# One buffer instead of two for the compacted squared norms of an attention layer

## The edit

n2c had a buffer for each of the two groups; now both groups write and read the same one. VectorE's write of a group therefore waits for the refinement of the group just before it, and no longer for that of the group before the previous one. The instructions, their sizes and their order on each engine are the same.

```diff
-        n2c = sb("n2c", [P, 2, 2, 8])
+        n2c = sb("n2c", [P, 2, 8])
...
-                s2, K = n2c[:, g, :, :].rearrange("p r h -> p (r h)"), (t * 2 + g) * 8
+                s2, K = n2c[:, :, :].rearrange("p r h -> p (r h)"), (t * 2 + g) * 8
...
-                    nc.gpsimd.tensor_tensor(rn[:, r * 8:r * 8 + 8], n2c[:, j // 2, r, :], half_neg[:, 0:8], ALU.pow).then_inc(refined, 4)
+                    nc.gpsimd.tensor_tensor(rn[:, r * 8:r * 8 + 8], n2c[:, r, :], half_neg[:, 0:8], ALU.pow).then_inc(refined, 4)
...
-                nc.scalar.activation(rn0[:, g, :], n2c[:, g, :, :].rearrange("p r h -> p (r h)").bitcast(mybir.dt.int32), ACT.Exp,
+                nc.scalar.activation(rn0[:, g, :], n2c[:, :, :].rearrange("p r h -> p (r h)").bitcast(mybir.dt.int32), ACT.Exp,
...
-                at_least(eng, refined, (t * 2 + j // 2) * 8 - 8)
-                nc.vector.tensor_reduce(n2c[:, j // 2, r, :], n2[:, r, :, :], AX.X, ALU.max).then_inc(n2c_ready, 1)
+                at_least(eng, refined, (t * 2 + j // 2) * 8)
+                nc.vector.tensor_reduce(n2c[:, r, :], n2[:, r, :, :], AX.X, ALU.max).then_inc(n2c_ready, 1)
```

## What the kernel has to compute

```python
def l2norm(t):
    return t / jnp.maximum(jnp.linalg.norm(t, axis=-1, keepdims=True), 1e-12)
...
def attn_layer(x, Wqkv, qs, ksc, Wo):
    b, n, _ = x.shape
    qkv = x @ Wqkv
    q, k, v = jnp.split(qkv, 3, -1)
    sh = lambda t: t.reshape(b, n, HEADS, DIM_HEAD).transpose(0, 2, 1, 3)
    q, k, v = (sh(q), sh(k), sh(v))
    q = l2norm(q) * qs
    k = l2norm(k) * ksc
    ...
    q = q * cos * scale + rotate_half(q) * sin * scale
    inv = 1.0 / scale
    k = k * cos * inv + rotate_half(k) * sin * inv
    out = local_attention(q, k, v)
    out = out.transpose(0, 2, 1, 3).reshape(b, n, INNER)
    return out @ Wo
...
for i in range(DEPTH):
    x = attn_layer(shift_tokens(x), Wqkv[i], q_scale[i], k_scale[i], Wo[i]) + x
    x = ffn_layer(shift_tokens(x), ln_g[i], ln_b[i], W1[i], b1[i], W2[i], b2[i]) + x
```

## Where the time went without the edit

| | |
|---|---|
| median of 3 runs | 1978.99 us (1970.81 to 1980.45) |
| the profiled execution | 1980.45 us |
| its span | 1978.6 us |
| TensorE matmuls busy | 1787.3 us (90%) |
| ScalarE busy | 1493.9 us (76%) |
| VectorE busy | 1460.4 us (74%) |
| GpSimd busy | 1405.9 us (71%) |
| chain that ended last | PE 37%, issue 22%, POOL 17%, DVE 9%, ACT 3% |
| costliest group | L394, the rotary sum on POOL: 384 of 1279 ns, 490.8 us |

### Profiler output for the unedited kernel

One profiled execution on the slowest core, in us unless ns is written; L12 is line 12 of the kernel. 1 busy time (PEld: TensorE's weight loads), 2 busy tenths in 40 slices (PEclk: granted clock), 3 DMA queues, 4 the chain that ended last, 5 costly groups with the idle time before them and its releaser, 6 DMA issues.

```text
span 1978.6 us, 93984 instructions
## 1 busy us (share of the span) xinstructions
PE 1787.3 (90%) x33712; PEld 1334.3 (67%) x33712; DVE 1460.4 (74%) x4213; ACT 1493.9 (76%) x5600; POOL 1405.9 (71%) x2347
## 2 busy tenths in 40 slices
PE   7996999978999977999977999978999989999977
PEld 4664777755777754777754777764777764777763
DVE  6886878847888846888856888846888857778856
ACT  6874888865888864888864888864888865888863
POOL 4326888856888855888855888855888856888841
PEclk9996999989999989999988999989999989999989
DMA  3002223213222212322312322212323211223210
GB/s 130 14 12 76 67 69 79 66 36 87 69 73 73 68 34 79 76 67 69 79 37 69 76 73 65 73 39 58 87 69 80 65 48 39 70 69 79 65 46 22
DMA packets 135291, 126.20 MB, mean 64 GB/s; under 512 B 18096, under 2 KB 133136, under 8 KB 134160
## 3 DMA queue, kind: packets, MB, share of 16 engines
q1 hardware_dynamic: 135056, 123.06, 24.4%
HBM read 19.85 MB, written 1.05 MB: 11 GB/s over the span
## 4 chain that ended last, share of the span: by engine, by line
PE 37%; issue 22%; POOL 17%; DVE 9%; ACT 3%; POOLq 2%; DVEq 1%; ACTq 0%
PE bank L1379 6%; POOL tsum L394 6%; DVE ts_ L954 4%; PE bank L1358 4%; PE bank L1317 4%; POOL w_nat L423 4%; PE bank L1365 3%; PE bank L1360 3%; PE bank L1359 3%; PE bank L1325 3%; PE bank L1451 2%; PE bank L1453 2%; PE bank L1344 2%; PE bank L1464 2%; POOL rn L445 2%
## 5 line engine op out<-in xcount | busy, mean ns | idle before, releaser
L394 POOL TENSOR_TENSOR tsum<-tc_,ts_ 128x512 f32<-128x512 f32 x384 | 490.8, 1279 | 96.8 <-DVE ts_ L954 76.4
L605 ACT ACTIVATE prob<-bank,nmax 128x64 f32<-128x64 f32 x1536 | 465.6, 331 | 46.0 <-DVE nmax L903 45.6
L423 POOL TENSOR_TENSOR w_nat<-tsum,rn 128x512 f32<-128x512 f32 x384 | 397.0, 1044 | 19.7 <-POOL tsum L394 5.3
L945 DVE TENSOR_REDUCE n<-nat 128x8 f32<-128x512 f32 x384 | 262.5, 683 | 197.8 <-ACT nat L622 193.8
L622 ACT ACTIVATE nat<-bank 128x512 f32<-128x512 f32 x384 | 239.2, 624 | 153.0 <-PE bank L1360 151.9
L605 ACT ACTIVATION_READ_ACCUMULATOR prob<-bank,nmax 128x1 f32 x1536 | 344.5, 224 | 0.0
L1358 PE MATMUL bank<-w_hi,xs 128*128 128x512 f32 x576 | 279.5, 485 | 53.7 <-DVE ts_ L954 51.3
L954 DVE TENSOR_TENSOR ts_<-bank,ropeL 128x256 f32<-128x256 f32 x768 | 286.6, 415 | 0.0
L949 DVE TENSOR_TENSOR tc_<-bank,ropeL 128x512 f32<-128x512 f32 x384 | 261.5, 681 | 0.0
L1365 PE MATMUL bank<-idf,w_nat 128*128 128x128 f32 x1536 | 241.3, 280 | 12.0 <-POOL w_nat L423 10.6
L1360 PE MATMUL bank<-w_hi,xs_lo 128*128 128x512 f32 x576 | 232.0, 403 | 0.0
(11 more groups left out here) (137 smaller groups left out, 3499.4 us busy)
## 6 DMA issues: line engine op xcount, KB each, us to landing
vspace<-v_nat SPq DMA_DIRECT2D x576, 128.0 KB
vspace<-v_nat SPq DMA_DIRECT2D x382, 64.0 KB, 2.0
nat<-w_qkv SPq DMA_DIRECT2D x5, 1536.0 KB, 7.0
wo<-w_o SPq DMA_DIRECT2D x6, 512.0 KB, 4.0
w<-w SPq DMA_DIRECT2D x6, 341.0 KB, 3.0
shared<-w_qkv SPq DMA_DIRECT2D x1, 1536.0 KB, 11.1
w<-w SPq DMA_DIRECT2D x6, 192.0 KB, 3.0
x_nat<-x SPq DMA_DIRECT2D x4, 256.0 KB, 3.5
```

What stands on the lines that cost most here:

```text
L394: nc.gpsimd.tensor_tensor(tsum[:, r, :], tc_[:, r, :], ts_[:, r, :], ALU.add).then_inc(sum_ready, 1)
L423: nc.gpsimd.tensor_tensor(w_nat[:, r, :].rearrange("p (h d) -> p h d", d=D), tsum[:, r, :].rearrange("p (h d) -> p h d", d=D), rn[:, r * 8 ...
L605: last = nc.scalar.activation(probs[:, slot * SEEN:(slot + 1) * SEEN], SB[b][:, i * SEEN:(i + 1) * SEEN], ACT.Exp, bias=nmax[:, p, 8 * G + ...
L945: nc.vector.tensor_reduce(n2[:, r, :, 0], sq[:, r, :].rearrange(heads3, d=D), AX.X, ALU.add).then_inc(n2_ready, 1)
```

## Measured

Run time went up by 1.7%.

The changed kernel took 2007.18 us (2006.48 to 2012.51), the kernel before 1975.3 us on the same occasions (1970.81 to 1980.45). The ratio is 1.0167 with a 95% interval of 1.0131 to 1.0202: about 32 us slower. In the last three experiments two of the ten runs of the kernel before took 6819.93 and 7270.32 us; they are in its median of 1977.54 us there (1976.98 without them) and not in the ratios.

What follows compares the result with a forecast made beforehand. TensorE, with the VectorE work it triggers, was taken to bound a tile. The new loop, 0.08 + 1.07 + 0.08 + 10.54 + 3.57 = 15.34 us against 14.97, added 31 to 38 us: 2012 us, range 1991 to 2024.

Steps and rivals of the forecast that it cites:

- the stall: VectorE, due to write n2c for the second head group at 918.16, waits until refinement ends at 919.22: 1.06 us.
- Its loop: From refinement's end through n2c, o_nat, transpose and the next tile's second sum to refinement's end again: 15.34 us a tile.
- two estimates of 0.08 us for signalling between engines: Estimated signalling from refinement's end to VectorE's start, and from o_nat's end to TensorE's transpose: 0.08 us each.
- the tile before at 14.97 us: Steady tile of the kernel before, average of 15.24 and 14.70 us between starts of GpSimd's second rotary sum.
- the loss at 0.37 to 0.45 a tile: Added time per steady tile, from the new loop of 15.34 us against 14.97: 0.37 to 0.45 us.
- the forecast of 31 to 38 us: Added time in the whole kernel: the loss per tile over 14 steady tiles in each of 6 layers.
- The even loss: The same loss, 0.37 to 0.45 us, was counted for each of the 14 steady tiles in each layer.
- The layer starts: Beginnings of the 6 layers, outside the steady tiles: claimed to have slack; no size was given.
- the wait of the first group: VectorE's write of n2c for the other head group: its wait for refinement was claimed to be met already.
- The prediction's rival: VectorE's 1.59 us idle behind o_nat absorbs the stall if transposes can slip: 1981 us; within half a per cent, chance 0.09.
- One step: Steady attention tile of the kernel before: bounded by TensorE together with the VectorE work it triggers, 14.97 us on average.

Runs made afterwards that it cites:

- the last three experiments: One small GpSimd step more: in the first group's refinement, changed kernel, 2038.39 us; in the second group's, changed kernel, 2011.64 us; in the first group's, kernel before, 1993.38 us.

## Review

### Why the prediction was right, and where it was not

The prediction was 2012 us, within 1991 to 2024, and the changed kernel took 2007.18 us, 1.67% more than the kernel before.

The cause is a wait that closes a loop. With one buffer, VectorE may write the compacted norm of a tile's third piece only when GpSimd has finished refining the first two. VectorE reaches that write about 1 us too early and stands still (87.0 us in 92 times), and the next large work in its queue is the two products that make o_nat, the divided attention output, for which TensorE then waits: 47.6 us in all against 9.9 before. With the new order imposed on this group's writes alone, and both buffers kept, the kernel took 2007.64 us, as much as the changed kernel (2007.18); with it imposed on the other group's writes alone it took 1977.64 us against 1976.63. With the one buffer kept and the write merely moved behind o_nat in VectorE's queue it took 1976.79 us: the loss was gone.

The prediction said that the stall repeats in every tile instead of being paid once, because the refinement itself follows the delayed work. Its loop runs from the end of the refinement to n2c, o_nat, the transpose, the output projection, the residual, the rotary products, the second sum and the refinement again, and it put this at 15.34 us. One tile of the trace after has 0.03 us from the refinement's end to n2c, 921.93 - 920.81 = 1.12 to the end of o_nat, 0.14 to the transpose, 932.55 - 922.07 = 10.48 to the second sum and 920.78 - 917.22 = 3.56 to the refinement's end: 15.33. The mean tile is 15.27. And the loop answers as a loop does: one more step of 0.37 us in this refinement made the mean tile 0.37 us longer (15.64) and the kernel 2038.39 us, while the same step in the other group's refinement left it at 2011.64.

The prediction's sum held two estimates of 0.08 us for signalling between engines, with no row behind them. They were each off and by luck made up for each other: GpSimd's end to VectorE's start took 0.03, VectorE's end to TensorE's start 0.14. The Trainium skill, Perfetto Trace Analysis, section DVE / Act Engine Instruction, says that an instruction's reported end is the moment its last bytes are acknowledged and that the semaphore has to propagate after it. The trace agrees that there is a gap behind the end, of 0.14 us in this pair of engines.

The prediction took the tile before at 14.97 us and the loss at 0.37 to 0.45 a tile; the upper figure was not worked out. The mean over the layers was 14.915 and the loss 15.273 - 14.915 = 0.358. Over the 13 intervals between tiles in each of 6 layers this is 27.9 us in the traces, so the forecast of 31 to 38 us was a few us too high, also because it counted 14 tiles a layer. The even loss was an average too: it read the stall, 1.06 us, from one tile of the shorter kind, and that kind lost 0.52 us (14.70 to 15.22), where the longer kind, with a write only 0.69 us too early, lost 0.15 (15.24 to 15.39). The timed difference of 32 us agrees with both, as its interval reaches from 26 to 40 us. The layer starts were said to have slack, and the rest of the program from the first residual to the last indeed took 561.6 us against 562.2.

The prediction said that the wait of the first group is met already. It is: imposed alone, it cost VectorE 0.5 us in the whole kernel.

The prediction's rival was that the 1.59 us of idle time behind o_nat on VectorE would swallow the stall, if the transpose could slip without moving the output projection. VectorE's own queue did swallow it (in one tile of the changed kernel that idle time was down to 0.71 us), but the time of the kernel didn't depend on VectorE's queue. Before, o_nat ended at 919.23 and TensorE was free for the transpose at 919.81: 0.58 us of room, less than the stall of 1.06 us that this tile was due. The neighbour has the same room (905.02 - 904.44) for a stall of 0.69. What exceeds it is 0.48 and 0.11 us, near to the 0.52 and 0.15 that the shorter and the longer tiles lost. Nor could the transpose slip alone, as the output projection nearly kept its distance: it began 2.13 us behind the transpose before and 2.00 us behind it after.

One step was incomplete: the prediction said that TensorE, together with the VectorE work that it triggers, bounds a steady tile of the kernel before. If that were all, a longer refinement would have cost nothing there, for GpSimd had half a microsecond of idle time in each tile. One small product more in the first group's refinement, 0.37 us, made it 0.15 us slower a tile (0.24 in the longer tiles, 0.04 in the shorter ones) and 1993.38 us in all, and TensorE waited for GpSimd's products 52 times instead of 16. So the refinement was partly in the path already, in the longer tiles above all; what the change did was to put it there fully in every tile.

The profile's chain that ended last could mislead here. GpSimd's share rose from 17 to 27% and TensorE's fell from 37 to 23%, which looks like a kernel that became bound by GpSimd. GpSimd's work was as before (1401.8 us against 1405.9), it idled more, and the same extra product in the second group's refinement cost 0.02 us a tile. The Trainium skill, Perfetto Trace Analysis, section Optimization Strategy, says that the same gap repeating on the engine that should be saturated can mean that there isn't enough room for the next tile, and names the buffer count. The trace agrees: TensorE's new gap of mostly 0.25 to 0.63 us a tile comes from a missing buffer, though one that TensorE neither reads nor writes: VectorE fills it and GpSimd frees it.

### What to carry to other kernels

In this kernel a write into a buffer that was not free yet held everything behind it in its engine's queue. Where an order is added, look at what stands there and at whether the engine that takes it has slack, not at the slack of the engine that stalls. Then ask whether the release of the buffer itself follows the delayed work: if it does, sum the loop from rows and compare it with the present tile, and the difference is paid once a tile. Read more than one tile for it: here two neighbours differed by 0.54 us before the change and lost 0.15 and 0.52 us by it. Where a buffer must go, moving the write behind the urgent instruction can bring the time back: here the smaller buffer was had at no measurable cost (ratio 1.0004, 0.9983 to 1.0024), by writing one small reduction after the two products instead of before them.

### What the runs showed of the hardware that was not expected

In these traces a small GpSimd product of 128x16 mostly takes 0.22 us and starts 0.30 us after its predecessor when it waits for it. The product added in the experiments, which signalled a semaphore of its own, cost 0.37 us: 0.37 from the start of the step before it to its own, and 0.30 on to the next. Where the extra 0.07 us lies was not tried.
